# Low parts of a feed-forward block moved from GpSimd to VectorE, casts to ScalarE, with the branch test turned and PSUM banks shifted by one

## What was changed

The low part of the gated product moves from GpSimd to VectorE (`gated_lo`), its high part in every tile to ScalarE (`gated_hi`), at fixed places after certain products (`CAST_AFTER`, `LOW_AFTER`). The output's layer norm and residual sum move from GpSimd to VectorE: `output_stats` centres straight from PSUM instead of copying, `output_sum` scales and adds. GpSimd keeps the inverse roots alone. The layer norm work of token tiles 1 and 3 takes other places in VectorE's order, some of it one segment later. The branch test is turned, so that the code without low bits comes first. Product number pos uses bank (pos + 1) % 6 instead of pos % 6. The loop over the middle segments is written out.

```diff
--- before.py
+++ after.py
@@ -366,7 +366,7 @@
             segment(-1, "first", None)
             segment(0, "mid", "first")
-            with eng.Fori(1, NT - 1) as t:
+            for t in range(1, NT - 1):
                 segment(t, "mid", "mid")
             segment(NT - 1, "last", "mid")
@@ -544,14 +544,6 @@
                     pool.wait_ge(pv_done, q * NSTEP + KEYS_USED[c])
                     v_stage(q + 1, c).then_inc(v_in, 1)
-            def normalised_add(dst, res, src, y, slot, nth, ready):
-
-                pool.tensor_tensor(y, src, mv[:, slot, :, 0:1].to_broadcast([128, NB, D]), ALU.subtract).then_inc(ln_sub, 1)
-                pool.wait_ge(ln_sub, nth + 1)
-                pool.tensor_tensor(y, y, rstd[:, slot, :].unsqueeze(2).to_broadcast([128, NB, D]), ALU.mult).then_inc(ln_mul, 1)
-                pool.wait_ge(ln_mul, nth + 1)
-                pool.tensor_tensor(dst, res, y, ALU.add).then_inc(ready, 1)
-
             def root(what):
                 inverse_root(LN2_NTH[what], LN2_SLOT[what])
@@ -560,25 +552,10 @@
             pool.sem_inc(o_ready, 1)
-            between = {(-1, 3): [(root, ("ffn", 2))], (0, 1): [(root, ("att", 3))], (0, 2): [(root, ("ffn", 3))]}
-
-            def gpsimd_segment(t, kind, prev):
-                if prev == "mid":
-
-                    inverse_root(t + (3 * NT - 1), 0)
-                    pool.wait_ge(rstd_ready, t + 3 * NT)
-                    pool.wait_ge(oy_copied, t)
-                    o = x1[:, bass.ds((t - 1) * NB, NB), :]
-                    normalised_add(o, o, o_y, o_y, 0, t - 1, o_ready)
-                for pos, stage, m in products(kind):
-                    if stage == "up":
-
-                        pool.wait_ge(uh_ready, done("u", t, kind, prev, pos))
-                        pool.tensor_tensor(g_l[0][:, m, :], u_f[m % 2][:], g_h[0][:, m, :].bitcast(F32), ALU.subtract).then_inc(u_low, 1)
-                        if isinstance(t, int):
-                            run(between, (t, m))
-
-            ffn_tiles(pool, gpsimd_segment)
+            for what in LN2_ORDER[5:]:
+                root(what)
+            for t in range(NT - 1):
+                inverse_root(3 * NT + t, 0)
             for half in range(2):
                 blocks = slice(2 * half, 2 * half + 2)
                 pool.wait_ge(tail_var, half + 1)
@@ -663,16 +640,18 @@
                 act.wait_ge(accT_done, NQ * NT - 1)
                 act.activation(acc_sb[:], ps[:, B_ACC + (NT - 1) % 2, :], ACT.Copy).then_inc(acc_out, 1)
-            def gated_hi(m):
-
-                act.wait_ge(ff_dve, done("dve", -1, "first", None, FFN_PLAN.index(("up", m, 1))))
+            def gated_hi(m, t, kind, prev):
+
+                act.wait_ge(ff_dve, done("dve", t, kind, prev, FFN_PLAN.index(("up", m, 1))))
                 act.activation(g_h[0][:, m, :], u_f[m % 2][:], ACT.Copy).then_inc(uh_ready, 1)
             between = {
-                (-1, "gate", 1): [(gated_hi, 0)], (-1, "gate", 2): [(gated_hi, 1)],
-                (-1, "gate", 3): [(gated_hi, 2), (gated_hi, 3), (evacuate_last,)],
-                (0, "h1", 2): [(copy_attnT, NT - 1, B_MID)], (0, "h2", 0): [(ffn_input_hi, 2)], (0, "down", 0): [(ffn_input_hi, 3)]}
+                (-1, "gate", 3): [(evacuate_last,)],
+                (0, "h1", 2): [(copy_attnT, NT - 1, B_MID)], (0, "h2", 0): [(ffn_input_hi, 2)], (1, "h1", 3): [(ffn_input_hi, 3)]}
             act.wait_ge(scales_ready, 1)
+
+            CAST_AFTER = {"first": {("gate", 1): (0,), ("gate", 2): (1,), ("gate", 3): (2, 3)},
+                          "mid": {("gate", 1): (0,), ("h2", 0): (1,), ("gate", 3): (2,), ("h2", 1): (3,)}, "last": {}}
             def scalar_segment(t, kind, prev):
                 for pos, stage, m in products(kind):
@@ -687,7 +666,7 @@
                             act.activation(y_sb[:, cols], ps[:, TAIL_DOWN[half], 0:TILE // 2], ACT.Copy, scale=sc_sb[:, 4 * MB:4 * MB + 1]).then_inc(tail_y, 1)
                         continue
                     act.wait_ge(ff_mm, done("mm", t, kind, prev, pos))
-                    bank = ps[:, pos % FF_BANKS, :]
+                    bank = ps[:, (pos + 1) % FF_BANKS, :]
                     if stage == "gate":
                         other, before = earlier(("gate",), pos, 2, MB)
@@ -710,6 +689,8 @@
                         scale = sc_sb[:, k * MB + m:k * MB + m + 1]
                         act.activation(g_f[gelu_buffer(pos)][:], bank, ACT.Gelu, scale=scale)
                         act.activation(g_h[gen][:, m, :], bank, ACT.Gelu, scale=scale).then_inc(ff_act, 1)
+                    for cast in CAST_AFTER[kind].get((stage, m), ()):
+                        gated_hi(cast, t, kind, prev)
                     run_between(between, t, stage, m)
             ffn_tiles(act, scalar_segment)
@@ -919,7 +900,7 @@
             vector_extra = {
                 (1, 3): [(all_lo,)], (1, 4): [(any_lo,)],
                 (2, 4): [(stats_att, 0)], (2, 5): [(make_x1, 0)], (2, 6): [(stats_ffn, 0)], (2, 8): [(copy_flag,), (norm_ffn, 0)],
-                (3, 0): [(stats_att, 1)], (3, 1): [(make_x1, 1)], (3, 2): [(stats_ffn, 1)], (3, 4): [(norm_ffn, 1)],
+                (3, 0): [(stats_att, 1)], (3, 2): [(make_x1, 1)], (3, 4): [(stats_ffn, 1)], (3, 6): [(norm_ffn, 1)],
                 (3, 8): [(ffn_input, 0)], (3, 11): [(ffn_input, 1)], (3, 12): [(stats_att, 2)]}
             def vector_step(q, s):
@@ -950,20 +931,38 @@
             between = {
                 (-1, "up", 3): [(make_x1, 2), (stats_ffn, 2)], (-1, "h1", 0): [(normalise, NQ - 1, NT - 1)],
-                (0, "h1", 1): [(norm_ffn, 2)], (0, "up", 1): [(stats_att, 3)], (0, "h2", 0): [(ffn_input, 2), (make_x1, 3)],
-                (0, "up", 2): [(stats_ffn, 3)], (0, "h2", 1): [(norm_ffn, 3)], (0, "down", 0): [(ffn_input, 3)]}
+                (0, "h1", 1): [(norm_ffn, 2)], (0, "h2", 0): [(ffn_input, 2)], (0, "h2", 1): [(stats_att, 3)], (0, "h2", 2): [(make_x1, 3)],
+                (0, "h2", 3): [(stats_ffn, 3)], (1, "h1", 1): [(norm_ffn, 3)], (1, "up", 1): [(ffn_input, 3)]}
+
+            def gated_lo(m, t, kind, prev):
+
+                dve.wait_ge(uh_ready, done("u", t, kind, prev, FFN_PLAN.index(("up", m, 1))))
+                dve.tensor_tensor(g_l[0][:, m, :], u_f[m % 2][:], g_h[0][:, m, :].bitcast(F32), ALU.subtract).then_inc(u_low, 1)
+
+            LOW_AFTER = {"first": {("up", 1): (0,), ("up", 2): (1,), ("up", 3): (2, 3)},
+                         "mid": {("up", 1): (0,), ("h2", 0): (1,), ("up", 3): (2,), ("h2", 1): (3,)}, "last": {}}
+
+            def output_sum(t):
+
+                dve.wait_ge(oy_copied, t + 1)
+                dve.wait_ge(rstd_ready, 3 * NT + t + 1)
+                for n in range(NB):
+                    rows = x1[:, NB * t + n, :]
+                    i = dve.scalar_tensor_tensor(rows, o_y[:, n, :], rstd[:, 0, n:n + 1], rows, ALU.mult, ALU.add)
+                i.then_inc(o_ready, 1)
             def output_stats(t):
                 dve.wait_ge(yT_done, t + 1)
                 dve.wait_ge(o_ready, t + 1)
-                if not isinstance(t, int) or t < NT - 1:
-                    dve.tensor_copy(o_y.rearrange("p n d -> p (n d)"), ps[:, B_YT, :]).then_inc(oy_copied, 1)
                 stats(lambda n: ps[:, B_YT, n * D:(n + 1) * D], t + 3 * NT, 0)
+                for n in range(NB):
+                    i = dve.tensor_scalar(o_y[:, n, :], ps[:, B_YT, n * D:(n + 1) * D], mv[:, 0, n, 0:1], None, ALU.subtract)
+                i.then_inc(oy_copied, 1)
             def vector_segment(t, kind, prev):
                 for pos, stage, m in products(kind):
-                    bank = ps[:, pos % FF_BANKS, :]
+                    bank = ps[:, (pos + 1) % FF_BANKS, :]
                     if stage == "gate":
                         dve.wait_ge(ff_act, done("act", t, kind, prev, pos))
@@ -977,19 +976,18 @@
                         if used is not None:
                             dve.wait_ge(u_low, used)
                         dve.scalar_tensor_tensor(u_f[m % 2][:], bank, half_sc[:, 1, m:m + 1], r_f[m % 2][:], ALU.mult, ALU.mult).then_inc(ff_dve, 1)
-                        if kind == "first":
-                            run_between(between, t, stage, m)
-                            continue
-                        dve.wait_ge(ff_dve, done("dve", t, kind, prev, pos))
-                        dve.tensor_copy(g_h[0][:, m, :], u_f[m % 2][:]).then_inc(uh_ready, 1)
                     elif stage in ("h1", "h2"):
                         gen = {"h1": 1, "h2": 2}[stage]
                         dve.wait_ge(ff_act, done("act", t, kind, prev, pos))
                         dve.tensor_tensor(g_l[gen][:, m, :], g_f[gelu_buffer(pos)][:], g_h[gen][:, m, :].bitcast(F32),
                                           ALU.subtract).then_inc(g_low, 1)
+                    for low in LOW_AFTER[kind].get((stage, m), ()):
+                        gated_lo(low, t, kind, prev)
                     run_between(between, t, stage, m)
```

(18 more changed lines are left out.)

## The computation

```python
x = L0_attn_x                                     # (1, 2048, 128)
x = x + layernorm(attention(layernorm(x)))        # 16 heads, d_qk 12, scores clipped to +-80, softmax, @ W_O
# feed-forward, tlin(x, w, s) = (x @ w.T) * s, hidden width 512
n = layernorm(x)
h = silu(tlin(n, w1_w, w1_s)) * tlin(n, w2_w, w2_s)
h = gelu(tlin(h, h1_w, h1_s), approximate=False)
h = gelu(tlin(h, h2_w, h2_s), approximate=False)
x = x + layernorm(tlin(h, w3_w, w3_s))
```

## Where the time went without the edit

| | before |
|---|---|
| time, median of 3 | 408.87 us (408.31 to 409.72) |
| profiled execution | 412.89 us, span 411.0 us, granted clock 0.97 |
| busy share of PE, DVE, ACT, POOL | 92%, 83%, 80%, 20% |
| from 330 to 340 us: PE busy, granted clock | 7.12 us, 0.94 |
| from 340 to 350 us: PE busy, granted clock | 10.00 us, 0.89 |
| from 350 to 360 us: PE, DVE, ACT, POOL busy | 9.69, 9.32, 6.08, 8.31 us |

### Profiler output for the unedited kernel

How to read it: one execution, slowest core, us unless ns; L and a number is a source line. 1 busy time by engine, 2 the same in 40 slices (tenths; PEclk the granted TensorE clock), 3 DMA queues, 4 the chain that set the end, 5 groups by cost and what they waited for, 6 DMA issues and landing times. The chain is left out here.

```text
span 411.0 us, 7908 instructions
## 1 busy us (share of the span) xinstructions
PE 376.9 (92%) x2562; PEld 177.0 (43%) x2562; DVE 342.1 (83%) x754; ACT 328.7 (80%) x398; POOL 82.4 (20%) x93
## 2 busy tenths in 40 slices
PE   3997999998999999999999899998969979999993
PEld 2763432322333232233233243333335858777772
DVE  5798888899798889999789997999778795968654
ACT  2358799998799999999999999998867735656562
POOL 4148220000000000100000100121016250817251
PEclk9998899998899999999999999999989998999998
DMA  5056395942423111322211210000000000000000
GB/s 160 26 155 204 110 235 178 335 116 63 129 87 86 38 38 38 121 89 87 86 38 38 81 34 2 0 2 1 2 3 2 0 0 2 26 0 26 2 26 26
DMA packets 17925, 27.67 MB, mean 67 GB/s; under 512 B 3396, under 2 KB 9156, under 8 KB 17892
## 3 DMA queue, kind: packets, MB, share of 16 engines
q1 hardware_dynamic: 14652, 21.32, 17.2%
q0 software_dynamic: 3248, 6.03, 5.3%
HBM read 20.00 MB, written 7.34 MB: 67 GB/s over the span
## 5 line engine op out<-in xcount | busy, mean ns | idle before, releaser
L651 ACT ACTIVATE p_sb<-ps 128x1024 f32<-128x1024 f32 x272 | 252.9, 1113 | 13.0 <-PE ps L1123 12.9
L1144 PE MATMUL ps<-p_sb,v_quad 128*9 128x512 f32 (+3 forms) x1280 | 147.1, 543 | 0.0
L830 DVE TENSOR_SCALAR p_sb<-p_sb 128x1024 f32<-128x1024 f32 x192 | 127.6, 692 | 13.8 <-ACT p_sb L651 12.7
L1123 PE MATMUL ps<-q_st,k_st 48*128 48x512 f32 (+3 forms) x640 | 115.7, 431 | 11.1 <-ACT p_sb L651 7.8
L1123 PEld LDWEIGHTS ps<-q_st,k_st 48*128 48x128 f32 x640 | 53.9, 189 | 115.3 <-ACT p_sb L651 104.2
L839 DVE SCALAR_TENSOR_TENSOR p_sb<-p_sb,msk 128x512 f32<-128x512 f32 (+1 forms) x80 | 47.7, 596 | 8.5 <-ACT p_sb L651 8.2
L711 ACT ACTIVATE gf<-ps,sc_sb 128x512 f32<-128x512 f32 x32 | 22.1, 690 | 32.9 <-PE ps L1224 32.9
L517 POOL TENSOR_TENSOR v_quad<-v_all,zeros 128x144 f32<-128x144 f32 x16 | 10.4, 655 | 174.0 <-PE ps L1144 174.0
L1144 PEld LDWEIGHTS ps<-p_sb,v_quad 128*9 128x9 f32 x1280 | 21.0, 89 | 47.1 <-issue 32.3
L840 DVE TENSOR_SCALAR p_sb<-p_sb 128x512 f32<-128x512 f32 (+1 forms) x80 | 37.9, 473 | 0.0
L513 POOL TENSOR_TENSOR rstd<-var_eps,neg_half 128x4 f32<-128x4 f32 x13 | 17.1, 1315 | 94.2 <-DVE var_eps L732 94.0
(11 more groups left out here) (123 smaller groups left out, 377.2 us busy)
## 6 DMA issues: line engine op xcount, KB each, us to landing
q_st<-q_parts SPq DMA_DIRECT2D x24, 192.0 KB
k_st<-k_parts SPq DMA_DIRECT2D x48, 96.0 KB
q_parts<-part SPq DMA_DIRECT2D x32, 64.0 KB
k_parts<-part SPq DMA_DIRECT2D x32, 64.0 KB
w_hi<-in_h POOLq DMA_DIRECT2D x1, 2048.0 KB, 14.2
w_all<-in_h SPq DMA_DIRECT2D x1, 2048.0 KB, 9.5
k_st<-k_parts POOLq DMA_DIRECT2D x16, 96.0 KB, 2.9
q_st<-q_parts POOLq DMA_DIRECT2D x8, 192.0 KB, 3.8
```

Source lines behind the costliest of these rows:

```text
L651: act.activation(p_sb[:, s % PBUF, 2 * half:2 * half + 2, :], ps[:, slot:slot + 2, :], ACT.Exp, scale=SCALE).then_inc(exp_done, 1)
L830: i = dve.tensor_scalar(p, p, LO, HI, ALU.max, ALU.min)
L1123: i = pe.matmul(ps[:, 2 * slot + bank, first:first + TILE - c0], k_st[rows, kb // NB, key:key + 128], q_st[rows, t, hp * TILE + c0:(hp + 1 ...
L1144: i = pe.matmul(ps[32 * head:32 * head + VW, B_ACC + t % 2, c0:], v_quad[:, kb, head, :], p_sb[:, s % PBUF, 2 * unit + bank, first:first + ...
```

## Timing with the edit

The edit saved 1.1% of the run time.

The changed kernel takes 404.8 us (median of 20 runs, 402.35 to 409.18) against 409.32 us for the kernel before (20 runs, 407.81 to 414.42). The ratio is 0.989, with a 95% interval of 0.9867 to 0.9914: 1.1% faster, within the forecast range and 0.4 us from its centre. The profiled execution took 404.93 us with a span of 402.8 us.

What follows compares the result with a forecast made beforehand. TensorE sets the feed-forward pace, so only its stalls can be won: 1.5 us (start) + 2.5 (tile 0) + 0.5 (tiles 1 and 2) = 4.5 us, giving 404.4 us, 8 times in 10 between 400.8 and 407.6.

Steps and rivals of the forecast that it cites:

- The stall of tile 0: Tile 0: TensorE's 2.80 us wait for a slow GpSimd subtraction, 4.5 us with the lower clock, goes with VectorE subtracting.
- The new stall before down: Tile 0: tile 3's statistics stand between h2's low parts on VectorE, so product down waits about 2 us.
- The size in tile 0: Tile 0: the 4.5 us stall goes, down waits about 2 us on a full VectorE; 2.5 us won.
- Tiles 1 and 2: Feed-forward tiles 1 and 2: added VectorE work delays products, but waits for GpSimd go; net 0.5 us won.
- The feared bank stall: Tile 1: banks that up and h2 want come free later, stalling 1 to 1.6 us; less in tile 2.
- The waits for GpSimd's last low part: Tiles 1 and 2: these waits, 0.8 us each, go.
- The start: Feed-forward start: without the jump's 2.55 us gap and with an earlier-freed bank, TensorE begins some 2 us sooner; 1.5 us won.
- the tail is the same: End of the kernel: claimed unchanged, with no term in the sum.

## Looking back

### Why the prediction was right in its sum and wrong in its cause

The main cause of the gain is the place of the layer norm work in VectorE's order, together with the written-out segments that allow it. Put alone into the kernel before, with GpSimd still making every low part, it took the kernel to 404.15 us, ratio 0.9847; the whole change measured 404.8 us, ratio 0.989. The engine moves alone gave 406.66 us, ratio 0.9897. The two gains don't add, as both remove parts of the same stall: tile 0, from tile 2's transposes to the first output's, took 18.73 us before, 14.32 with the places alone, 17.78 with the engine moves alone and 15.17 with both. By the profiles the places alone give 4.6 us of the whole change's 5.9.

**The stall of tile 0: right that it goes, wrong why.** The prediction said that a GpSimd subtraction of 1.64 us made the 2.80 us stall before h1, and that moving it to VectorE (0.69 us) removes it. But the changed kernel with the low parts back on GpSimd has no such wait and took 400.84 us. Before, the two statistics and the residual sum of tile 3 stood between the gated products on VectorE, so the last gated product reached GpSimd late: VectorE made it at 335.24 us, 3.3 us behind the one before, with 1.4 us of statistics between them. With tile 3's work back in those places, and VectorE making the low parts, waits of 1.21 and 0.47 us return, the matmuls behind them start 0.43 us apart again, and tile 0 takes 17.80 us. So the step that failed is the cause of the stall: the engine's speed was taken for it, and it was the order of VectorE's work.

**The new stall before down: right.** The prediction counted about 2 us of waiting for the last low part of h2; the changed kernel waits 1.71 us there. The chain is the one it named, the tile 3 work between the low parts of h2, with a 0.90 us wait for GpSimd's root in it. With the low parts back on GpSimd the wait is 0.85 us: half of it comes from VectorE's fuller load.

**The size in tile 0.** The forecast was 2.5 us; the stretch is 3.56 us shorter, of which 0.45 us are the transposes of tile 3 that moved into tile 1. That leaves 3.1 us.

**Tiles 1 and 2.** The forecast was 0.5 us won; measured 21.99 to 22.47 and 21.87 to 21.31 us, 0.1 us won, or 0.5 us if the 0.45 us of moved transposes are set aside. The feared bank stall of 1 to 1.6 us in tile 1 did not come: two steps of 0.51 us between matmuls instead of 0.23, about 0.6 us, and before had two like them (0.55 and 0.54). The waits for GpSimd's last low part, which the prediction put at 0.8 us each, were 0.40 and 0.41 us; they are gone.

**The start: the size, and what follows at the end.** The forecast was 1.5 us; measured are 2.06 us, with the gap gone and the clock at its full level. The jump to the branch without low bits made the gap, as said: with the test turned back it is 2.61 us, with no releaser but TensorE's issue. The first bank was needed too: with the old bank order and the turned test TensorE waits 1.27 us for ScalarE's last exp. The Trainium skill's page "Runtime: NRT & Kernel Launch", section "Instruction fetch mechanics", says that instructions are prefetched in sequence and that a taken branch outside the window held must wait for a fetch. The trace agrees: 2.49, 2.55 and 2.61 us of issue in three profiles with the jump, and a gap of 2.19 us in the fourth; none of issue without it. But "the tail is the same" failed. The changed kernel's end is 8.12 us against 6.92, and with the test turned back 6.87. Over the eight profiles the turned test lost there 0.5 to 1.3 us of the 2.1, and the kernel with the test turned back took 404.84 us, the same as the changed one.

**Not seen at all: attention.** The prediction placed every gain behind 304 us. The new places of tile 1's layer norm work take 1.4 us out of the last quad of attention. Before, the residual sum stood ahead of a copy that TensorE needed, and ScalarE waited 1.30 us for scores; the kernel with the engine moves alone, which keeps the old place, still has a 1.31 us wait, and all six profiles with the new place lack it.

The sum by profiles is 1.4 (attention) + 2.1 (start) + 3.1 (tile 0) + 0.5 (tiles 1 and 2, moved transposes set aside) - 1.2 (end) = 5.9 us, against 4.5 us between the medians. That the forecast of 4.5 us came so near is in part luck. It missed 1.4 us in attention, 0.6 us at the start and 0.6 us in tile 0, all to the good, and 1.2 us at the end to the bad; the remaining 1.4 us lie between the profiles and the medians, whose runs spread by more than that, and no run accounts for them.

Writing out the segments was never run by itself. But two kernels with tile 3's work in its old places, one written out and one with the loop, take 76.1 and 76.3 us over tiles 0 to 3, so the gain is the places'. What stays open is how the engine moves alone come to 3.9 us between medians (2.7 us against the 20 runs of before) when the profiles show 1.9.

### What to carry to other kernels

A stall that the trace puts down to a slow engine may be made by what stands ahead of that engine's input. Before moving the work to a faster engine, move the unrelated instructions out of the chain that feeds it: here that alone gave the gain, and with the new places in, moving the low parts as well made the stretches 1.9 us longer.

Turning a branch test may only move the jump: here 2.1 us were won at the start of the branch and 0.5 to 1.3 us lost at the end, so look at both. The order of the banks has to be read against the stage before: here the bank of the first product decided 1.3 us.

### What the runs showed of the hardware

- A jump over TensorE's other branch left it without an instruction for 2.5 to 2.6 us in three profiles and for 2.2 us in a fourth. After it, at once or up to 1.5 us later, the matmuls started 0.43 us apart instead of 0.23 for 3.0 to 3.4 us; the granted clock of that time was 0.50, the lower of the two levels.
- A wait's length alone did not decide whether the clock fell. It fell after the 2.80 us wait of before, after two waits of 1.21 and 0.47 us close together, and after a wait of 1.27 us at the end of attention. It stayed at 1.00 after the 1.71 us wait before down and after one of 1.42 us in tile 1.
- With the jump at the end instead, in four profiles against four, the instruction queue moved 15 packets instead of 14 and the last two stores landed in 2.3 to 2.9 us instead of 1.9.
- VectorE and GpSimd hold each other up. With GpSimd making the low parts and VectorE the casts, a subtraction of 0.69 us took 1.39 us beside a GpSimd one, and the low parts of h2 averaged 891 ns before against 689 after. GpSimd's side shows it too: in the kernel before its subtractions in tiles 0 to 2 took 1.29 to 1.30 us, but 1.64 to 1.68 us where VectorE had started a low part of h2 0.16 us earlier, the 1.64 us one in front of the long stall among them. The Trainium skill's page "SBUF — State Buffer", section "SBUF: two separate sides", says that the two engines share a port pair, which one of them locks for a whole instruction, among others when VectorE has two SBUF inputs. The trace agrees on that subtraction. With GpSimd making the low parts and ScalarE the casts, the average of the same low parts was 708 ns: there a low part of h2 ran beside a GpSimd subtraction for about 0.2 us at most.
